# Attention projections with scaled half-precision operands, and a rearranged opening

## What was changed

The high and low parts of the four projection weights, of the normalised rows and of the contexts become half precision (float16). Each weight gets a power of two as scale, taken from the sum of its squares; the rows are multiplied by 1024; the scales are undone where the results are read from PSUM. The squares are taken in one pass over each weight, into bfloat16, with the row sums accumulated, and a matmul against ones adds the rows. All four raw weights have places of their own and are loaded at once. The value bias leaves the value blocks and is folded into the output bias by a product with the raw output weight. ScalarE instead of VectorE reads the value blocks from PSUM. In the opening, the three value blocks are cut into twelve pieces put between the maxima products, and the low part of the output weight is made in steps 7, 9, 15 and 17 of the first turn.

```diff
-    w_h = {n: (keep if n == "o" else sb)(f"w{n}_high", [P, KC, H], F32R) for n in "qkvo"}
-    w_l = {n: (keep if n == "o" else sb)(f"w{n}_low", [P, KC, H], F32R) for n in "qkvo"}
+    w_h = {n: (keep if n == "o" else sb)(f"w{n}_high", [P, KC, H], F16) for n in "qkvo"}
+    squares_q = sb("squares_q", [P, KC, H], BF16)
+    squares_k = sb("squares_k", [P, KC, H], BF16)
+    bv_wide = sb("bias_v_wide", [P, KC, P])
+    sb("spare_high", [P, 512])
+    w_l = {n: (keep if n == "o" else sb)(f"w{n}_low", [P, KC, H], F16) for n in "qkvo"}
+    raw_v = sb("weight_v_raw", [P, KC, H])
+    squares_vo = sb("squares_vo", [P, KC, H], BF16)
+    w_sums = keep("weight_square_sums", [P, 4])
+    w_pow = keep("weight_powers", [P, 4])
+    w_scale = keep("weight_scales", [P, 4])
...
-    xT_h = sb("xT_high", [P, KC, S], F32R)
-    xT_l = sb("xT_low", [P, KC, S], F32R)
+    xT_h = sb("xT_high", [P, KC, S], F16)
+    xT_l = sb("xT_low", [P, KC, S], F16)
+    raw_o = sb("weight_o_raw", [P, KC, H])
...
-    cT_h = keep("ctxT_high", [P, O, S], F32R)
-    cT_l = keep("ctxT_low", [P, O, S], F32R)
+    cT_h = keep("ctxT_high", [P, O, S], F16)
+    cT_l = keep("ctxT_low", [P, O, S], F16)
...
+    raw_w = {"q": probs[:, 0], "k": probs[:, 1], "v": raw_v, "o": raw_o}
...
-        load_weight("q", Wq, 0)
-        load_weight("k", Wk, 1)
+        load_weight("q", Wq)
+        load_weight("k", Wk)
+        load_weight("v", Wv)
...
+        load_weight("o", Wo)
+        turned = bv.rearrange("(o e j d) -> j e d o", o=O, e=2, j=GH)
+        for j in range(GH):
+            for e in range(2):
+                lo = 32 * j + D * e
+                sp.dma_start(bv_cols[lo:lo + D, :], turned[j, e], allow_slow_non_contiguous=True).then_inc(bv_in, 16)
...
-        sp.wait_ge(w_split, 1)
-        sp.wait_ge(squared, KC)
-        load_weight("v", Wv, 0)
...
-            pool.tensor_tensor(cT_l[:, o, :], ctx_raw[:, o % 2, :], cT_h[:, o, :].bitcast(F32), ALU.subtract).then_inc(c_l, 1)
+            pool.tensor_tensor(cT_l[:, o, :], ctx_raw[:, o % 2, :], cT_h[:, o, :], ALU.subtract).then_inc(c_l, 1)
...
+        pool.wait_ge(bv_in, 8 * 16)
         for c in range(KC):
-            pool.wait_ge(w_high, 3 * KC + c + 1)
-            pool.tensor_tensor(w_l["o"][:, c, :], probs[:, 1, c, :], w_h["o"][:, c, :].bitcast(F32), ALU.subtract).then_inc(o_low, 1)
+            pool.tensor_scalar(bv_wide[:, c, :], ones[:], bv_cols[:, c:c + 1], None, ALU.mult).then_inc(bv_ready, 1)
...
         def squares(n):
-            i = "qk".index(n)
-            for c in range(KC):
-                src = probs[:, i, c, :].rearrange("p (a u e d) -> p a e d u", u=2, e=2, d=D)
-                dst = (cT_h, cT_l)[i][:, c, :].rearrange("p (a e d u) -> p a e d u", u=2, e=2, d=D)
-                act.activation(dst, src, ACT.Square).then_inc(squared, 1)
+            i = "qkvo".index(n)
+            src = raw_w[n][:].rearrange("p c n -> p (c n)")
+            act.wait_ge(w_in[n], 128 if n == "o" else 16)
+            if n in "qk":
+                src = src.rearrange("p (a u e d) -> p a e d u", u=2, e=2, d=D)
+                dst = (squares_q, squares_k)[i][:].rearrange("p c n -> p (c n)").rearrange("p (a e d u) -> p a e d u", u=2, e=2, d=D)
+            else:
+                if n == "o":
+                    act.wait_ge(squared, i)
+                dst = squares_vo[:].rearrange("p c n -> p (c n)")
+            act.activation(dst, src, ACT.Square, accum_out=w_sums[:, i:i + 1]).then_inc(squared, 1)
 
         def weight_high(n):
             i = "qkvo".index(n)
-            act.wait_ge(w_in[n], 128 if n == "o" else 16)
-            for c in range(KC):
-                src, dst = probs[:, i % 2, c, :], w_h[n][:, c, :]
+            act.wait_ge(scaled, i + 1)
+            for c in range(0, KC, 2):
+                src, dst = (w[:, c:c + 2, :].rearrange("p c n -> p (c n)") for w in (raw_w[n], w_h[n]))
                 if n in "qk":
                     src = src.rearrange("p (a u e d) -> p a e d u", u=2, e=2, d=D)
                     dst = dst.rearrange("p (a e d u) -> p a e d u", u=2, e=2, d=D)
-                act.copy(dst, src).then_inc(w_high, 1)
+                act.activation(dst, src, ACT.Identity, scale=w_scale[:, i:i + 1]).then_inc(w_high, 1)
 
         def side_high(n, item, at):
 
             what, i = item
-            if what not in "qk":
+            if what == "o":
                 return
             bank = START_BANKS[at % 3] if n == 0 and item in ahead else side
             act.wait_ge(side_full, at + 1)
+            if what == "v":
+                for e in range(2):
+                    dst = v_one[:, n % 2, i, :, 2 * e, :].rearrange("p (a j) d -> p a j d", j=GH)
+                    src = bank[:].rearrange("p (a e j d) -> p e a j d", e=2, j=GH, d=D)[:, e]
+                    act.mul(dst, src, VS).then_inc((v_half, side_free)[e], 1)
+                return
             part = 2 * "qk".index(what)
             if qk_number(n, item) > 0:
                 act.wait_ge(qk_l, qk_number(n, item))
             act.activation(qk_sum[:], bank[:], ACT.Identity, bias=b_qk[:, part // 2, i:i + 1],
-                           scale=s_qk[:, part // 2, i:i + 1].bitcast(F32)).then_inc(side_free, 1)
+                           scale=s_read[:, part // 2, i:i + 1]).then_inc(side_free, 1)
 
         def turned_high(n, t):
             p = rot_at[("x", t), n]
             act.wait_ge(rot_full, p + 1)
-            act.copy(xT_h[:, :, t * P:t * P + P], rot[p % RING][:].rearrange("p (c t) -> p c t", c=KC)).then_inc(xTh, 1)
+            act.mul(xT_h[:, :, t * P:t * P + P], rot[p % RING][:].rearrange("p (c t) -> p c t", c=KC), XS).then_inc(xTh, 1)
...
+        squares("q")
         weight_high("q")
-        weight_high("k")
         for t in range(T):
             turned_high(0, t)
-        squares("q")
         squares("k")
+        weight_high("k")
+        squares("v")
         act.wait_ge(factor_step, FACTORS)
         side_high(0, ("q", 0), side_at[("q", 0), 0])
+        weight_high("v")
         side_high(0, ("k", 0), side_at[("k", 0), 0])
-        weight_high("v")
         side_high(0, ("q", 1), side_at[("q", 1), 0])
         side_high(0, ("k", 1), side_at[("k", 1), 0])
+        squares("o")
+        act.wait_ge(const_a, ONES)
+        for i in range(3):
+            side_high(0, ("v", i), side_at[("v", i), 0])
         weight_high("o")
...
         def weight_low(n):
+            i = "qkv".index(n)
+            for c in range(0, KC, 2):
+                dve.wait_ge(w_high, i * 2 + c // 2 + 1)
+                src, high, dst = (a[:, c:c + 2, :].rearrange("p c n -> p (c n)") for a in (raw_w[n], w_h[n], w_l[n]))
+                if n in "qk":
+                    src = src.rearrange("p (a u w) -> p u a w", u=2, w=2 * D)
+                    high, dst = (a.rearrange("p (a w u) -> p u a w", u=2, w=2 * D) for a in (high, dst))
+                    for u in range(2):
+                        part = dve.scalar_tensor_tensor(dst[:, u], src[:, u], w_scale[:, i:i + 1], high[:, u], ALU.mult, ALU.subtract)
+                else:
+                    part = dve.scalar_tensor_tensor(dst, src, w_scale[:, i:i + 1], high, ALU.mult, ALU.subtract)
+                part.then_inc(w_split, 1)
+
+        def weight_low_o(c):
+            dve.wait_ge(w_high, 3 * 2 + c // 2 + 1)
+            dve.scalar_tensor_tensor(w_l["o"][:, c, :], raw_o[:, c, :], w_scale[:, 3:4], w_h["o"][:, c, :], ALU.mult, ALU.subtract).then_inc(o_low, 1)
+
+        def weight_scale(n):
+
             i = "qkvo".index(n)
-            for c in range(KC):
-                dve.wait_ge(w_high, i * KC + c + 1)
-                src, high, dst = probs[:, i % 2, c, :], w_h[n][:, c, :].bitcast(F32), w_l[n][:, c, :]
-                if n in "qk":
-                    src = src.rearrange("p (a u e d) -> p a e d u", u=2, e=2, d=D)
-                    high, dst = (a.rearrange("p (a e d u) -> p a e d u", u=2, e=2, d=D) for a in (high, dst))
-                last = dve.tensor_tensor(dst, src, high, ALU.subtract)
-            last.then_inc(w_split, 1)
+            power, total = w_pow[:, i:i + 1], work[1][:, i:i + 1]
+            dve.wait_ge(rows_sum, i + 1)
+            dve.tensor_scalar(power, total, TINY, None, ALU.max).then_inc(scale_step, 1)
+            dve.wait_ge(scale_step, 3 * i + 1)
+            bits = power.bitcast(I32)
+            dve.tensor_scalar(bits, bits, 1, EXPONENT, ALU.logical_shift_right, ALU.bitwise_and).then_inc(scale_step, 1)
+            dve.wait_ge(scale_step, 3 * i + 2)
+            dve.tensor_scalar(w_scale[:, i:i + 1].bitcast(I32), bits, -1.0, SCALE_EXP, ALU.mult, ALU.add).then_inc(scaled, 1)
+            undo, exponent = (inv_qk[:, i:i + 1], UNDO_X_EXP) if n in "qk" else (pow_vo[:, i - 2:i - 1], UNDO_EXP)
+            dve.tensor_scalar(undo.bitcast(I32), bits, 1.0, exponent, ALU.mult, ALU.add).then_inc(scale_step, 1)
+            if n == "o":
+                dve.wait_ge(scale_step, 3 * 4)
```

(186 more changed lines are left out.)

## What the kernel has to compute

```python
import jax, jax.numpy as jnp
def layernorm(x):            # over the last axis, eps 1e-5, no weights
    return (x - x.mean(-1, keepdims=True)) / jnp.sqrt(x.var(-1, keepdims=True) + 1e-5)

def attention(x, Wq, bq, Wk, bk, Wv, bv, Wo, bo):   # 32 heads of 16 channels
    heads = lambda a: a.reshape(8, 512, 32, 16).transpose(0, 2, 1, 3)
    q, k, v = heads(x @ Wq + bq), heads(x @ Wk + bk), heads(x @ Wv + bv)
    probs = jax.nn.softmax(jnp.einsum('bhqd,bhkd->bhqk', q, k) / 4.0, axis=-1)
    ctx = jnp.einsum('bhqk,bhkd->bhqd', probs, v).transpose(0, 2, 1, 3).reshape(8, 512, 512)
    return ctx @ Wo + bo

def quantized(x, w, scale):
    return jnp.einsum('bsi,io->bso', x, w.astype(jnp.float8_e4m3fn).astype(x.dtype)) * scale

def reference(x, Wq, bq, Wk, bk, Wv, bv, Wo, bo, gate_w, up_w, down_w, gs, us, ds):
    # x (8, 512, 512); Wq..Wo (512, 512); gate_w, up_w (512, 1536); down_w (1536, 512); all float32
    x = x + layernorm(attention(layernorm(x), Wq, bq, Wk, bk, Wv, bv, Wo, bo))
    h = layernorm(x)
    f = quantized(jax.nn.silu(quantized(h, gate_w, gs)) * quantized(h, up_w, us), down_w, ds)
    return x + layernorm(f)
```

## The kernel as it stood

| what | before |
|---|---|
| median of 3 runs | 1595.85 us (1593.07 to 1595.88) |
| the profiled execution's own time | 1594.42 us |
| its span | 1592.6 us |
| TensorE busy | 1531.3 us (96%) |
| VectorE busy | 1087.8 us (68%) |
| ScalarE busy | 905.5 us (57%) |
| GpSimd busy | 721.2 us (45%) |
| granted TensorE clock, mean | 0.986 |

### Profiler output for the unedited kernel

The page is one execution under the profiler, slowest core; times in us unless marked ns, Lnnn a source line. Parts: engine busy times, 40 slices in busy tenths (PEclk is TensorE's granted clock), DMA queues, the critical chain, the costliest instruction groups (busy, mean ns, idle before and its releaser), DMA issues.

```text
span 1592.6 us, 23371 instructions
## 1 busy us (share of the span) xinstructions
PE 1531.3 (96%) x8288; PEld 715.1 (45%) x8288; DVE 1087.8 (68%) x2000; ACT 905.5 (57%) x1622; POOL 721.2 (45%) x626
## 2 busy tenths in 40 slices
PE   5899999999999999999999999799999999999996
PEld 4433344344344344344334333155555555555553
DVE  5788888888898798898898878643525435254343
ACT  4287777787777777877777877733222222222221
POOL 3246456555655745745745753334323233232322
PEclk8899999999999999999999999999999999999998
DMA  4413223322322323322322313512110120101110
GB/s 138 95 51 99 62 64 89 110 66 86 109 65 86 105 68 92 92 74 85 99 75 63 101 47 108 166 47 65 55 53 27 53 76 31 53 27 53 54 53 27
DMA packets 95036, 118.26 MB, mean 74 GB/s; under 512 B 23364, under 2 KB 54084, under 8 KB 94916
## 3 DMA queue, kind: packets, MB, share of 16 engines
q1 hardware_dynamic: 94920, 116.77, 25.4%
HBM read 52.71 MB, written 21.50 MB: 47 GB/s over the span
## 4 chain that ended last, share of the span: by engine, by line
PE 86%; DVE 5%; ACT 3%; SPq 2%; issue 2%; DMA 1%; POOL 1%; DVEq 0%; ACTq 0%; POOLq 0%
PE side L1053 22%; PE ring L1457 21%; PE contexts L1133 13%; PE down_sums L1471 11%; PE scores L1117 10%; PE maxima_scores L1094 6%; DVE maxima L904 2%; ACT probs L812 1%; PE maxima_scores L1102 1%; PE ring L1439 1%; PE down_sums L1053 1%; ACT qk_sum L741 1%; SPq L438 1%; SPq L444 0%; PE maxima_scores L1106 0%
## 5 line engine op out<-in xcount | busy, mean ns | idle before, releaser
L904 DVE TENSOR_REDUCE maxima<-maxima_scores 128x1 f32<-128x512 f32 x1024 | 653.1, 680 | 98.4 <-PE maxima_scores L1094 92.9
L812 ACT ACTIVATE probs<-scores 128x512 f32<-128x512 f32 x1024 | 554.3, 600 | 198.8 <-PE scores L1117 195.3
L1094 PE MATMUL maxima_scores<-k_stack,q_stack 64*128 64x512 f16 x1024 | 323.5, 384 | 8.4 <-DVE maxima L904 6.6
L1117 PE MATMUL scores<-q_stack,k_stack 64*128 64x512 f16 x1024 | 315.1, 384 | 13.8 <-ACT probs L812 10.4
L1307 POOL TENSOR_TENSOR fuse_low<-fuse,fuse_high 128x512 fp32r<-128x512 f32 x96 | 137.4, 1431 | 361.2 <-ACT fuse_high L1335 361.2
L1133 PE MATMUL contexts<-probs,v_around_ones 128*32 128x512 f32 x2048 | 274.7, 608 | 4.8 <-ACT ctx_raw L758 2.2
L1397 DVE SCALAR_TENSOR_TENSOR fuse<-ring,up_scale,gate 128x512 f32<-128x512 f32 x96 | 72.0, 751 | 302.1 <-PE ring L1457 287.4
L1117 PEld LDWEIGHTS scores<-q_stack,k_stack 64*128 64x128 f16 x1024 | 61.9, 94 | 323.1 <-ACT probs L812 216.2
L1335 ACT CAST fuse_high<-fuse 128x512 fp32r<-128x512 f32 x96 | 59.4, 619 | 259.3 <-PE down_sums L1471 235.2
L1471 PE MATMUL down_sums<-down_q,fuse_high 128*128 128x512 f32 x380 | 164.7, 434 | 0.0
L1471 PE MATMUL down_sums<-down_q,fuse_low 128*128 128x512 f32 x380 | 148.9, 392 | 0.0
(11 more groups left out here) (200 smaller groups left out, 2387.0 us busy)
## 6 DMA issues: line engine op xcount, KB each, us to landing
q_stack<-qkT SPq DMA_DIRECT2D x192, 64.0 KB, 2.0
k_stack<-qkT SPq DMA_DIRECT2D x192, 64.0 KB, 2.0
x_rows<-in_L_attn_hidden_states SPq DMA_DIRECT2D x8, 1024.0 KB, 5.7
x_residual<-in_L_attn_hidden_states SPq DMA_DIRECT2D x32, 256.0 KB, 2.9
middle_rows<-y SPq DMA_DIRECT2D x32, 256.0 KB, 3.5
x_rows_ffn<-middle_rows SPq DMA_DIRECT2D x8, 1024.0 KB, 5.7
x_residual_ffn<-middle_rows SPq DMA_DIRECT2D x8, 1024.0 KB, 7.9
out_rows<-y_ffn SPq DMA_DIRECT2D x32, 256.0 KB, 2.2
```

Source lines behind the costliest of these rows:

```text
L812: act.activation(probs[:, n % 2, j, :], work[(b * (GH * STEPS) + GH * n + j) % RING][:], ACT.Exp, scale=float(D) ** -0.5).then_inc(p_full, 1)
L904: dve.tensor_reduce(maxima[:, g % 2, at:at + 1], bank[:], AX.X, ALU.max).then_inc(rot_free, 1)
L1094: mm = pe.matmul(bank[:], q_st[half, s, qc * P:qc * P + P], k_st[half, s, :], start=True, stop=True)
L1117: mm = pe.matmul(work[i % RING][:], k_st[half, s, c * P:c * P + P], q_st[half, s, :], start=True, stop=True)
```

## On the chip

Faster: a run takes 1.7% less time than it did.

| what | before | after |
|---|---|---|
| median | 1595.17 us (4 runs, 1593.07 to 1595.88) | 1566.78 us (4 runs, 1566.15 to 1567.75) |
| ratio, 95% interval | | 0.983 (0.9818 to 0.9841) |
| the profiled execution's own time, its span | 1594.42, 1592.6 us | 1566.15, 1564.4 us |
| first scores matmul | 65.9 us | 62.7 us |
| first to last scores matmul (attention turns) | 975.6 us | 950.8 us |

The change made the kernel 28.4 us faster. In the two spans the gain is 28.2 us: 3.2 us of it lie in the opening, 24.8 us in the attention turns, nothing to speak of behind them. (The turns of the kernel before end at 1041.6 us, not at about 1010.)

The account below looks back on a forecast made before the run. TensorE was taken to bound the kernel where the change acts, busy 872.22 of 880 us. From 1595.9 us, 30 came off for projection products after new waits and 9 for the opening, giving 1557 us; range 1536 to 1578.

Parts of the forecast that it names:

- The likeliest case: Whole kernel: 1557 us, from 1595.9 less 30 in the attention stretch and 9 in the opening.
- The main cause: Attention stretch, bounded by TensorE: shorter projection products in half precision are time gained until VectorE takes over.
- The saving of work: Projection products: 1344 at 217 instead of 243 ns save 35 us; output products and first batch's add 2.
- The losses: Attention stretch: a fifth of the 37 us goes to TensorE's new waits for VectorE's maxima and ScalarE's exponentials; 30 stay.
- The opening: Before the first scores at 66.14 us: savings against scales, wider loads, bias product and ScalarE's longer list; net 9 us off.
- 4 us for the scales: Opening: squares pass, small matmul and three small operations before the first high parts, some 4 us, partly hidden by layernorm.
- taking the value blocks out of the chain: Opening: three blocks of value products, the longest 4.55 us, leave the chain by running between the maxima.
- The product of the value bias with the output weight: Opening: the bias product is named among the costs against the savings, with no size of its own.
- VectorE's relief: Attention stretch: VectorE, at 85%, loses the value copies to ScalarE, which has room; no separate size given.
- the strongest danger: VectorE and ScalarE, now copying awaited value blocks, pace steps; opening's 4 us unhidden; gains eaten, 1600 us; slower 0.03.
- The feed-forward pass: Feed-forward pass: its time stays as it was.

## Review

### Why the prediction was right, and where it was not

The time of 1566.8 us lies in the range of 1536 to 1578, and the direction was right. The likeliest case, 1557 us, forecast 39 us of gain where 28.4 came. Part of that closeness is luck: the saving was taken too small and the losses too small as well, and the two errors work against each other.

**The main cause was named rightly.** It is the type of the projection operands. With the types changed alone, the kernel took 1560.5 us against 1592.7 (ratio 0.9798, 0.9782 to 0.9815), and its attention turns fell from 975.6 to 948.3 us. That is the whole gain of the change (28.4 us) and a little more.

**The saving of work was undersized.** The prediction priced a product at 243 ns before and 217 ns after, 35 us for 1344, and called the entry into a group of six dear without pricing it. The chain of an undisturbed group shows 1.59 us before and 1.40 after, 0.19 us, of which 0.11 are the entry. For the 234 groups (1404 products) in the turns that is 44 us, where the prediction's prices give 37. TensorE's busy time in the turns did fall by 38.6 us.

**The losses were undersized more; this step failed.** The prediction let a fifth of the gain, 7 us, go to new waits and kept 30 us; the turns gained 24.8 of the possible 44 us, so 19 us were lost. The reason that the prediction gave, VectorE and ScalarE taking over, is right in kind, but it took their mean load (85% and 76% of the stretch) as measure. The loss sits in single steps that are already paced by something else. Steps 10, 11, 20 and 21 of a turn took as long as before: 3.86, 4.10, 3.71 and 4.32 us. In steps 10, 11 and 20 VectorE is busy nearly throughout, 4.08 of 4.11 us in step 11, and TensorE's maxima products start late behind it; in step 21 ScalarE is busy for all 4.3 us. This is read from the traces, no run took work out of these steps. Steps 5 and 27 grew, from 4.21 to 4.70 and from 4.09 to 4.76 us. In step 5 VectorE is late because two tiny operations wait for GpSimd. One takes 1.24 us where it takes 0.16 alone, and did so before the change; the other takes 0.72 to 1.19 us, where it took 0.36 to 0.61 before. With them moved away step 5 fell to 3.58 us. In step 27 ScalarE is late because it has waited 1.24 us for copies by DMA that land about 2 us after their issue (0.60 us of waiting before the change). With ScalarE's inversion of denominators one step later step 27 fell to 3.50 us. Both moves cost more elsewhere (step 3 rose by 3.8 us, step 31 by 2.2 us; the kernels took 1591.2 and 1574.1 us), so these waits cannot simply be had back. That a step gets longer than before, and not only fails to get shorter, comes from such fixed lengths meeting shorter steps; of this only the two places were tested.

**The opening was overrated.** The prediction took 9 us off; the first scores came 3.2 us earlier, at 62.7 us (62.3 to 63.9 in five traces with this opening). Its 4 us for the scales ahead of the first high part were well sized: the squares, the sum of the rows and the three small operations of the query weight take 3.7 us in the chain; the low part of that weight still starts no later than before, at 14.0 us against 14.8. The prediction counted on taking the value blocks out of the chain by putting them between the maxima. They stayed in the chain: TensorE alternates pieces of 0.75 us with maxima of 0.32 us. The product of the value bias with the output weight, which the prediction listed without a price, costs 3.4 us by itself (first scores at 59.3 us without it; 3.0 to 4.6 against the five traces). And the types alone already bring the first scores to 64.3 us in one trace; the 32 small matmuls of the channel sums fall from 4.23 to 0.84 us there. So only 0.4 to 2.0 us of the opening are left for its rebuilding, and the first turn gives them back: 117.5 and 116.9 us in two traces of the changed kernel, 116.0 with the types alone. The difference sits mostly in step 16 (3.81 and 3.52 against 2.37 us). The trace shows why: VectorE makes a piece of the low part of the output weight there, 1.5 us long, ahead of the maxima, and TensorE waits 1.07 us for them. What the first turn takes without these pieces was not run.

**The value copies were a side issue.** The prediction counted VectorE's relief among the gains and ScalarE's copies as the strongest danger. With the copies of the turns back on VectorE the time was 1566.8 us against 1565.8, and a turn took 120.51 against 120.56 us: neither.

**The feed-forward pass stayed** (551.1 and 550.8 us), as forecast.

### What to carry to other kernels

When the pacing engine gets faster by a fixed amount per step, go through the steps one by one: those paced by another engine, or by a chain of fixed length that crosses steps (a DMA copy, a GpSimd operation), give nothing or get longer, and a mean load of 85% does not show them; the busy time of each engine in a single step does. Price a change of matmul type by the distance of starts and by the entry into a group together, in an undisturbed place. Before moving a small operation out of a visible wait, look at what the other engine does at its new place. Change one part at a time: here the types alone were at least as good as the whole rewrite.

### What the runs showed of the hardware

- A matmul that moves only two columns still paid for its stationary operand's type: 32 channel sums against float32r squares took 4.23 us, against float16 squares 0.84 us. Part of that is clock: the last of the float32r ones start 213 ns apart at a granted clock that averages 0.68 over 26.10 to 28.80 us. At 1.00 they start 110 ns apart, the float16 ones 27 ns. The row with float16:

```profile
25.73 0.84 PE scores L1148 x32
```

- Behind float16 scores, the first float32r product of a group took 337 ns to the next start (median of 232 groups), the later ones 231; with float16 products it was 226 and 216.
- VectorE operations on four elements per partition took 1.13 to 1.27 us beside GpSimd operations of about 1.3 us, where they take 0.15 to 0.17 us elsewhere. In one row of seven, four took 0.55 to 1.25 us.
- After 3.5 us without a matmul TensorE's granted clock averaged 0.57 over the next 6 us, and six products took 2.67 us instead of 1.40.
